# Wide attention: high and low parts of a head in one stack, two matmuls per score tile, projections three pairs ahead

### Which function is being tuned?

```python
def _L1_xattn_ref(x, context, ln_gamma, ln_beta, w_q, w_kv, w_out, b_out, gate):
    xn = _layernorm(x, ln_gamma, ln_beta)
    q = (xn @ w_q).reshape(B, SQ, NUM_HEADS, DIM_HEAD)
    kv = context @ w_kv
    k, v = jnp.split(kv, 2, axis=-1)
    ...
    scores = jnp.einsum('bqhd,bkhd->bhqk', q * SCALE, k)
    attn = jax.nn.softmax(scores, axis=-1)
    out = jnp.einsum('bhqk,bkhd->bqhd', attn, v).reshape(B, SQ, INNER)
    out = out @ w_out + b_out
    return out * jnp.tanh(gate[0])
```

### Which lines change?

`parts` takes four quarters per pair: low k, high k, high q, low q, for both heads (64 partitions each). One ScalarE copy of the whole bank makes the two high quarters and one VectorE subtraction the two low ones; the scale 0.125 has moved from q into the split of `Wq`. Four DMA transfers per pair (two per head, 192 and 128 KB) build a stack in one of four slots: in rows 0 to 63 low k, high k, high q of one head, in rows 64 to 127 high k and low q of the same head. The score tile's first matmul contracts 128 rows: q's high and low part, one above the other, with high k twice. The second contracts the upper 64 rows: high q with low k. So two matmuls stand in place of three, for each of the two halves of a tile. Projections, and the splitting behind them, run three pairs ahead in place of one; v's first four projections come between and behind those of pairs 1 and 2, ahead of the first scores. The zeroing of `qh` and `ql` is gone. The next weights' loads are issued two at a time from the third pair on, the contexts' at the ends of batches, and the zeros of `expert_rows` in layer 0's feed-forward, the stage before, behind its own loads.

```diff
--- before.py
+++ after.py
@@ -1588,6 +1588,10 @@
             def _(sp):
                 for s, dst, src in next_loads:
                     sp.dma_start(dst, src).then_inc(s, 16)
+                clear = c.zrow[:, 0:D].unsqueeze(1)
+                for start in range(0, NO_ROW + ZERO_ROWS, B * S):
+                    rows = c.rows[start:min(start + B * S, NO_ROW + ZERO_ROWS), :].rearrange("(p t) d -> p t d", p=P)
+                    sp.dma_start(rows, clear.broadcast_to([P, rows.shape[1], D])).then_inc(c.rows_cleared, 16)
 
             @block.scalar
             def _(act):
@@ -2553,24 +2557,26 @@
...
+    AHEAD, SLOTS = 3, 4
+    KL, KH, Q = range(3)
+    stacked = [sem(f"stacked{i}") for i in range(SLOTS)]
+    in_slot = lambda m: (stacked[m % SLOTS], 64 * (m // SLOTS + 1))
     CHUNKS = [("Wq", 0), ("Wk", 0), ("Wv", 0), ("Wv", 1), ("Wq", 1), ("Wk", 1)]
     with ExitStack() as own:
         sb = lambda n, s, d=F32: own.enter_context(nc.sbuf_tensor(pre + n, s, d))
         ct = sb("ct", [P, 2, S])
-        qh = sb("qh", [P, 2, 2, S], F32R)
-        ql = sb("ql", [P, 2, 2, S], F32R)
-        kh = sb("kh", [P, 2, S], F32R)
-        kl = sb("kl", [P, 2, S], F32R)
+        parts = sb("parts", [P, 2, 4, S], F32R)
+        stack = sb("stack", [P, SLOTS, 2, 3, S], F32R)
         split_w = {k: [sb(k + n, [P, H * W64], F32R) for n in ("h", "l")] for k in ("Wq", "Wk", "Wv")}
         tok = [sb("tokens_" + n, [P, 2, 2, S], F32R) for n in ("h", "l")]
...
@@ -2590,17 +2596,27 @@
         with nc.Block() as block:
             @block.sync
             def _(sp):
-                for b in range(B):
-                    if b >= 2:
-                        sp.wait_ge(tl_ready, 2 * (b - 1))
+                def context(b):
+                    need(sp, tl_ready, 2 * (b - 1))
                     sp.dma_start(ct[:, b % 2, :], c.a["ctxT"][:, b * S:(b + 1) * S]).then_inc(ct_in[b % 2], 16)
-                    if b == 1:
-                        for s, dst, src in next_loads:
+
+                context(0)
+                context(1)
+                for m in range(M):
+                    sp.wait_ge(hi_ready, m + 1)
+                    sp.wait_ge(lo_ready, m + 1)
+                    need(sp, n_ready, 2 * (m - SLOTS + 1))
+                    for s in range(2):
+                        r = slice(W64 * s, W64 * (s + 1))
+                        sp.dma_start(stack[0:W64, m % SLOTS, s, :, :].bitcast(F32),
+                                     parts[r, m % 2, 0:3, :].bitcast(F32)).then_inc(in_slot(m)[0], 16)
+                        sp.dma_start(stack[W64:P, m % SLOTS, s, KH:Q + 1, :].bitcast(F32),
+                                     parts[r, m % 2, 1:4:2, :].bitcast(F32)).then_inc(in_slot(m)[0], 16)
+                    if m >= 2:
+                        for s, dst, src in next_loads[2 * (m - 2):2 * (m - 1)]:
                             sp.dma_start(dst, src).then_inc(s, 16)
-                        clear = c.zrow[:, 0:D].unsqueeze(1)
-                        for start in range(0, NO_ROW + ZERO_ROWS, B * S):
-                            rows = c.rows[start:min(start + B * S, NO_ROW + ZERO_ROWS), :].rearrange("(p t) d -> p t d", p=P)
-                            sp.dma_start(rows, clear.broadcast_to([P, rows.shape[1], D])).then_inc(c.rows_cleared, 16)
+                    if m % NP == NP - 1 and m // NP + 2 < B:
+                        context(m // NP + 2)
 
             @block.tensor
             def _(pe):
@@ -2618,11 +2634,11 @@
 
                 def project(m):
                     b, p = divmod(m, NP)
-                    need(pe, lo_ready, 3 * m)
+                    need(pe, lo_ready, m)
                     wait_split(b, 2 if p < NP // 2 and b == 0 else len(CHUNKS))
                     part = lambda k: [x[:, p * P:(p + 1) * P] for x in split_w[k]]
-                    split_product(QKB[:, 0:S], part("Wq"), [x[:, b % 2, 0, :] for x in tok])
-                    split_product(QKB[:, S:2 * S], part("Wk"), [x[:, b % 2, 1, :] for x in tok]).then_inc(qk_ready, 1)
+                    split_product(QKB[:, 0:S], part("Wk"), [x[:, b % 2, 1, :] for x in tok])
+                    split_product(QKB[:, S:2 * S], part("Wq"), [x[:, b % 2, 0, :] for x in tok]).then_inc(qk_ready, 1)
 
...
@@ -2634,14 +2650,14 @@
                 def scores(n):
                     m, s = divmod(n, 2)
                     if s == 0:
-                        pe.wait_ge(lo_ready, 3 * (m + 1))
+                        pe.wait_ge(*in_slot(m))
                     need(pe, p_ready, 2 * (n - 1))
                     for t in range(TPB):
                         o = NPS[n % 2][:, t * S:(t + 1) * S]
                         q = slice(t * P, (t + 1) * P)
-                        pe.matmul(o, qh[:, m % 2, s, q], kh[:, m % 2, :], start=True, stop=False)
-                        pe.matmul(o, qh[:, m % 2, s, q], kl[:, m % 2, :], start=False, stop=False)
-                        i = pe.matmul(o, ql[:, m % 2, s, q], kh[:, m % 2, :], start=False, stop=True)
+                        both = stack[:, m % SLOTS, s, :, :]
+                        pe.matmul(o, both[:, Q, q], both[:, KH, :], start=True, stop=False)
+                        i = pe.matmul(o, both[0:W64, Q, q], both[0:W64, KL, :], start=False, stop=True)
                     i.then_inc(n_ready, 1)
 
...
@@ -2687,17 +2703,19 @@
                 for s, all_loads in w["loaded"]:
                     pe.wait_ge(s, all_loads)
                 project(0)
+                project(1)
+                project_v(0, 0)
+                project(2)
+                for i in range(1, 4):
+                    project_v(0, i)
                 for m in range(M + 8):
                     b, p = divmod(m, NP)
                     for s in range(2):
                         n = 2 * m + s
                         if m < M:
                             scores(n)
-                        if s == 0 and m + 1 < M:
-                            project(m + 1)
-                        if m == 0 and s == 0:
-                            for i in range(4):
-                                project_v(0, i)
+                        if s == 0 and m + AHEAD < M:
+                            project(m + AHEAD)
                         if 0 <= n - 3 < 2 * M:
                             turn(n - 3)
                         if s == 0 and 0 <= m - 3 < M:
@@ -2713,11 +2731,9 @@
             def _(act):
                 def split(m):
                     act.wait_ge(qk_ready, m + 1)
-                    need(act, n_ready, 2 * (m - 1))
-                    for s in range(2):
-                        r = slice(W64 * s, W64 * (s + 1))
-                        act.activation(qh[r, m % 2, s, :], QKB[r, 0:S], ACT.Copy, scale=SC).then_inc(hi_ready, 1)
-                    act.copy(kh[:, m % 2, :], QKB[:, S:2 * S]).then_inc(hi_ready, 1)
+                    if m >= 2:
+                        act.wait_ge(*in_slot(m - 2))
+                    act.copy(parts[:, m % 2, 1:3, :].rearrange("p a n -> p (a n)"), QKB[:, :]).then_inc(hi_ready, 1)
 
...
@@ -2738,7 +2754,8 @@
                 def weight_high(n):
                     k, half = CHUNKS[n]
                     cols = slice(half * 512, (half + 1) * 512)
-                    act.copy(split_w[k][0][:, cols], w[k][:, cols]).then_inc(wh_ready, 1)
+                    act.activation(split_w[k][0][:, cols], w[k][:, cols], ACT.Copy,
+                                   scale=SC if k == "Wq" else 1.0).then_inc(wh_ready, 1)
 
                 weight_high(0)
                 weight_high(1)
@@ -2746,16 +2763,22 @@
                 act.activation(g2[:], w["gate"], ACT.Tanh).then_inc(gate_ready, 1)
                 act.wait_ge(gate_ready, 1)
                 act.activation(g2[:], g2[:], ACT.Copy, scale=gate).then_inc(gate_ready, 1)
-                act.wait_ge(zeroed, 2)
                 split(0)
-                for n in range(2, len(CHUNKS)):
-                    weight_high(n)
+                weight_high(2)
+                weight_high(3)
+                split(1)
+                copy_v(0, 0)
+                weight_high(4)
+                weight_high(5)
+                split(2)
+                for i in range(1, 4):
+                    copy_v(0, i)
                 for m in range(M + 8):
                     b, p = divmod(m, NP)
                     for s in range(2):
                         n = 2 * m + s
-                        if s == 0 and m + 1 < M:
-                            split(m + 1)
+                        if s == 0 and m + AHEAD < M:
+                            split(m + AHEAD)
                         if s == 1 and 0 <= n - 4 < 2 * M:
                             k = n - 4
                             act.wait_ge(tr_ready, k + 1)
@@ -2768,9 +2791,6 @@
                                 act.activation(pn[:, n % 4, t, :], NPS[n % 2][:, t * S:(t + 1) * S], ACT.Exp,
                                                bias=nm[:, n % 4, t:t + 1],
```

(40 more changed lines are left out.)

### What does the profiler show before the change?

How to read it: one execution, slowest core, us unless ns; L and a number is a source line. 1 busy time by engine, 2 the same in 40 slices (tenths; PEclk the granted TensorE clock), 3 DMA queues, 4 the chain that set the end, 5 groups by cost and what they waited for, 6 DMA issues and landing times. The chain is left out here.

```text
span 1517.6 us, 29026 instructions
## 1 busy us (share of the span) xinstructions
PE 1276.3 (84%) x9236; PEld 1043.7 (69%) x9236; DVE 1013.7 (67%) x3165; ACT 784.2 (52%) x1905; POOL 589.1 (39%) x985
## 2 busy tenths in 40 slices
PE   3899878996699999999685888862957899689998
PEld 2677655896588888888583666642946777468887
DVE  5788544355587777778466778752336888577776
ACT  1456543200687777777430545551312556358886
POOL 6477710001344444444354001123235778612222
PEclk9999979898799999999895999985976999789999
DMA  3753020000900000000004652201226642042120
GB/s 70 109 71 57 11 70 1 1 2 11 256 21 5 2 5 5 1 2 2 1 1 59 103 89 43 41 10 28 41 55 107 110 73 30 1 76 65 46 53 14
DMA packets 68198, 66.22 MB, mean 44 GB/s; under 512 B 8769, under 2 KB 55874, under 8 KB 68050
## 3 DMA queue, kind: packets, MB, share of 16 engines
q1 hardware_dynamic: 66290, 60.76, 21.3%
q0 software_dynamic: 1760, 3.61, 1.3%
HBM read 31.36 MB, written 12.58 MB: 29 GB/s over the span
## 5 line engine op out<-in xcount | busy, mean ns | idle before, releaser
L2812 POOL TENSOR_SCALAR L_pn<-L_pn,L_rs 128x256 f32<-128x256 f32 x128 | 138.7, 1084 | 191.1 <-DVE L_rs L2834 188.4
L483 ACT ACTIVATE L_pt<-bank 128x384 f32<-128x384 f32 x256 | 122.4, 492 | 73.8 <-PE bank L353 72.4
L587 POOL TENSOR_SCALAR_AFFINE_SELECT L_pt<-L_pt 128x254 f32<-128x254 f32 x256 | 105.3, 411 | 79.3 <-ACT L_pt L483 77.6
L342 PE MATMUL bank<-L_k_stack,L_q_stack 128*128 128x192 f32 x512 | 124.5, 333 | 8.5 <-DVE L_mx L652 8.5
L2768 ACT ACTIVATE L_pn<-bank,L_nm 128x256 f32<-128x256 f32 x256 | 119.6, 474 | 23.2 <-DVE L_nm L2857 23.2
L2210 DVE TENSOR_TENSOR F_hl<-F_hs,F_hh 128x512 fp32r<-128x512 f32 x128 | 102.2, 824 | 36.0 <-ACT F_hh L2147 35.9
L593 POOL TENSOR_SCALAR_AFFINE_SELECT L_pt<-L_pt 128x254 f32<-128x254 f32 x256 | 105.2, 411 | 0.0
L1257 DVE TENSOR_REDUCE L_mx<-bank 128x2 f32<-128x512 f32 x128 | 85.1, 680 | 29.4 <-PE bank L954 28.8
L353 PE MATMUL bank<-L_q_stack,L_k_stack 128*128 128x192 f32 x512 | 101.0, 283 | 4.2 <-DMA L_q_stack<-L_sh 4.0
L342 PEld LDWEIGHTS bank<-L_k_stack,L_q_stack 128*128 128x128 f32 x512 | 92.5, 211 | 14.0 <-DVE L_mx L652 11.8
L2857 DVE TENSOR_REDUCE L_nm<-bank 128x2 f32<-128x512 f32 x128 | 87.6, 685 | 19.0 <-PE bank L2644 18.0
(11 more groups left out here) (463 smaller groups left out, 3688.0 us busy)
## 6 DMA issues: line engine op xcount, KB each, us to landing
L_q_stack<-L_parts SPq DMA_DIRECT2D x144, 64.0 KB
L_k_stack<-L_parts SPq DMA_DIRECT2D x144, 64.0 KB
expert_rows<-zrow SPq DMA_DIRECT2D x8, 1024.0 KB, 9.8
F_gb<-gate_rows SPq DMA_DIRECT2D x32, 256.0 KB, 4.0
L_ct<-in_ctxT SPq DMA_DIRECT2D x32, 128.0 KB, 4.9
place_middle<-in_F_W SPq DMA_DIRECT2D x16, 256.0 KB, 5.4
place_last<-in_F_W SPq DMA_DIRECT2D x16, 256.0 KB, 4.9
place_first<-in_F_W SPq DMA_DIRECT2D x9, 256.0 KB
```

The lines of the kernel that those rows point to most:

```text
L342: m = pe.matmul(NPS[n % 2][:, t * W:(t + 1) * W], QS[:, r, h, t * P:(t + 1) * P], KS[:, r, h, lo[t]:lo[t] + W], start=not masked, stop=Tru ...
L483: act.activation(pt[:, n % PR, :, :], src, ACT.Exp, scale=scale).then_inc(p_ready, 1)
L587: g.affine_select(out=far, in_=far, compare_op=ALU.is_ge, fill=0.0, base=-1, pattern=[[WINDOW, TPB], [-1, P - 1]], channel_multiplier=1).t ...
L2812: g.tensor_scalar(pn[:, n % 4, 0, :], pn[:, n % 4, 0, :], rs[:, n % 4, 0:1], None, ALU.mult).then_inc(norm0_ready, 1)
```

### How fast was the old version?

| what | before |
|---|---|
| time, median of 3 runs | 1521.91 us (1521.24 to 1523.77) |
| profiled execution: time / span | 1519.31 / 1517.6 us |
| busy over the span: PE, DVE, ACT, POOL | 1276.3 (84%), 1013.7 (67%), 784.2 (52%), 589.1 us (39%) |
| mean granted TensorE clock | 0.914 |
| wide attention: first matmul, last turn of the layer norm | 381.7 us, 740.9 us |
| zeros to `expert_rows` | 8 transfers of 1024 KB and one of 512 KB, median 9.8 us to landing |

### What was expected?

The prediction took TensorE to bound the wide attention: 1521.9 less 30.2 for fewer score matmuls and 1.5 at the start gives 1490, with a little lost to height or a wait 1492 us, range 1485 to 1508.

### Did it help?

Run time went up by 3.8%.

| what | before | after |
|---|---|---|
| time, median | 1522.51 us (4 runs) | 1580.01 us (4 runs, 1578.1 to 1585.38) |
| ratio after / before, 95% interval | | 1.0383 [1.0355, 1.0412] |
| span of the profiled execution | 1517.6 us | 1576.7 us |
| wide attention, start of the first projection to start of the last turn of the layer norm | 381.7 to 741.0 us: 359.3 | 379.3 to 800.0 us: 420.7 |

The kernel became 3.8% slower. The stage grew by 61.4 us; the span by 59.1, since the stage began 2.4 us earlier. From the stage's last turn to the end of the span it is 776.6 us before and 776.7 after, so nothing of the loss lies elsewhere.

What follows compares the result with a forecast made beforehand.

Steps and rivals of the forecast that it cites:

- TensorE bounds the stage: Wide attention, 410 to about 725 us: TensorE busy 49.8 of every 50 us, still setting a pair's time after the change.
- two of six matmuls per score tile: Score matmuls: two fewer in each of 128 tiles, starts about 0.12 us apart, saving 30.2 us.
- 1.5 at the start: Start of wide attention: v's projections no longer between the first two score tiles, 1 to 2 us of idle time saved.
- The price of the 64-row matmul: Second score matmul, 64 rows: a possible cost of 0.04 us each for switching height, 11 us off the gain.
- height and waits together: Allowance in the sum for a little lost to the height or a wait, taking 1490 to 1492 us.
- The traffic: Copies building the stack: 0.66 MB per pair, about 140 GB/s, ordered three pairs ahead, some 14 us, so latency is hidden.
- the strongest way to slower: Half-partition copies at 110 GB/s or less: 6 us a pair, about 50 us more, 1575 us; slower overall given 0.10.
- The splits: Per head pair, one wider operation each: about 0.6 us on ScalarE, 0.8 on VectorE, both near 80% of pair time.

### Why was the prediction wrong?

The prediction expected 1492 us (1485 to 1508), 30 us faster; it was 57.5 us slower, 1580.01. "The stage" below is the wide attention, from its first projection to the last turn of its layer norm. "Height" is the number of rows that a matmul sums over.

**That TensorE bounds the stage, and goes on doing so, was right.** After the change it was busy 50.00 of 50 us between 600 and 650 us, at a granted clock of 1.00, and waited 0.9 us in 390 us.

**That two of six matmuls per score tile are worth 256 x 0.118 = 30 us was right, for matmuls of one height.** With the second score matmul put on 128 rows, its lower half against zeros, and all else of the change kept, the kernel took 1483.86 us against 1519.81 before: 36 us faster, 37.6 in the stage. Of the 7.4 us beyond 30.2, the prediction had put 1.5 at the start. There, between the first projection and 420 us, TensorE's waits did fall, from 9.2 us to 6.8; the rest was not taken apart.

**The price of the 64-row matmul was the step that failed.** The second score matmul sums over 64 rows and its neighbours over 128. The prediction named a price for this, 0.04 us for each such matmul or 11 us in all, from the length of the one-row bias matmul's record (321 ns against 280), and only as a possibility: its sum left about 2 us for height and waits together. It was 0.19 us for each change of height, two changes for each 64-row matmul, 99.0 us in all with some 4 us that arose at the start of the stage, where the clock differed too. This is the main cause, and it accounts for the whole result: the stage's 61.4 us more are the 99.0 by which it is longer than with full height, less the 37.6 by which full height is faster than the kernel before. That difference comes from one run. A change to the old kernel confirms it independently: half height for one of three score matmuls there, with no copy and no stack, added 97.2 us to the stage (1616.04 us in one run against 1519.37). With all six score matmuls of the old kernel at 64 rows, neighbours stood 0.12 us apart and the kernel took 1548.77 us in one run, so a 64-row matmul costs no more than a 128-row one; its neighbour of another height does. With the new tile's four matmuls sorted by height, so two changes in place of four, it took 1526.58 us.

Two errors were in the step. First, a record's length isn't a price where records overlap: the prediction had said so itself of the 0.28 us of a score matmul. The price was to be had from the trace of the kernel before, in TensorE's timeline at the stage's last output projection (start us, length us, operation), where sixteen matmuls of 128 rows, two of one row and again sixteen of 128 follow each other. The second fence is a narrower window in the first sixteen:

```profile
...
732.81 2.05 PE L2676 MATMUL bank<-place_middle,L_oT 128*128 128x128 f32 x16 [0.46 <-ACT L_oT L2779]
734.79 0.48 PE L2678 MATMUL bank<-att_bo,ones 1*128 1x128 f32 x2
735.20 2.05 PE L2676 MATMUL bank<-place_middle,L_oT 128*128 128x128 f32 x16
...
```

```profile
...
733.13 1.39 PE L2676 MATMUL bank<-place_middle,L_oT 128*128 128x128 f32 x11
```

Eleven matmuls of 128 rows take 1.39 us to the end of the last one's record of 0.28, so they start 0.11 us apart. From the first of the sixteen to the first of the next sixteen are eighteen matmuls and 2.39 us, where eighteen at 0.11 make 2.0. The 0.39 us between them is for two changes of height, one in and one out: 0.19 us each, the price measured after the change. Second, the two one-row matmuls stand side by side, so that there is one change for each of them, while the new score tile changed height at every matmul and so twice for each one of 64 rows. 512 changes at 0.19 us are 97 us against 30.2 gained, and that loss could be worked out from this trace.

What the timeline shows of the mechanism: at one height the load of the next weights starts while the matmul before it runs, 0.11 to 0.12 us ahead of its own matmul; where the height changes at every matmul it starts together with its matmul's record, and the distance becomes 0.31 us, about 0.19 of load and 0.12 of matmul. The Trainium skill, TensorEngine Tiling (Array Packing), section Key Properties, states the rule: "Changing tiling mode (not just tile) drains the TensorE". By that rule, 64x128 beside 128x128 are two modes. The traces agree that the change has a price, 0.19 us on average, and that the weight load no longer overlaps there; a drain as such they do not show.

**The traffic was judged rightly, and the strongest way to slower named the wrong cause.** The prediction took the DMA copies that build the stack for harmless, and named them as the strongest way to a slower kernel. That way foresaw 1575 us, by copies too slow for 140 GB/s (6 in place of 5.1 us a pair; for 64 pairs that is 58 us and not the 50 that it added). The time came 5 us from that by coincidence: TensorE waited for no copy, they landed in 3.0 to 3.1 us, and in the kernel with both matmuls at full height they ran at 128 to 146 GB/s beside a TensorE busy 50.00 of 50 us. The 109 GB/s seen after the change follows from the slower pace and is not its cause: the 0.66 MB copied per pair of heads, once in two tiles of 3.11 us, make about 105 GB/s.

**The splits** (the high and low parts of a pair, each now made in one operation) were sized well enough: 586 ns where about 0.6 us was expected on ScalarE, 680 ns where about 0.8 was expected on VectorE, and neither engine held TensorE.

### What carries over to other kernels?

In a stream of matmuls that keeps TensorE full, leave the height of the contraction alone: filling the missing rows with zeros once cost nothing per matmul here (0.12 us at 64 and at 128 rows alike), while each change between 64 and 128 rows cost 0.19 us on average, more than the matmul. Where both heights are needed, put equal ones side by side: with two changes in place of four the stage was 53.2 us shorter. The order tried here left two accumulations open in one bank and computed other scores, so a sorted order has to be one that keeps the result. To price a new form of instruction, read from the timeline the distances between starts, its neighbours' included, for the order in which it will really stand, and set them against the same number of matmuls of one form; and when a rival is named in a prediction, a run of the old kernel with that one form can settle it, as it did here.

### What did the runs show of the hardware?

- Height, not work, sets the price: the old kernel with a third of its score matmuls cut to half the rows became 6.4% slower (1616.04 us in one run against 1519.37).
- With all score matmuls on 128 rows a similar case is left: behind the product with v, whose weights are 64 columns wide, the first score matmul starts 0.31 us after the product's last and the second 0.22 to 0.23 us behind the first (723.73, 724.04 and 724.27 in the kernel before), in place of 0.12. It comes once per pair of heads, and in the kernel before as well. Whether the width alone does this was not tried.
- A stream of DMA copies at 128 to 146 GB/s into the memory from which TensorE reads didn't lengthen the distances of its matmuls: 0.12 us with and without it.
